# Where a rare branch's code lies, and when its flag is read: the softmax shift of a two-layer transformer kernel

## The chip, the core and the metric

One core of a Trainium2 chip runs the whole program in one launch. Its engines run their own instruction streams and meet at semaphores: TensorE (PE: matmuls; PEld: its weight loads), VectorE (DVE), ScalarE (ACT), GpSimd (POOL) and SyncE (SP), which issues transfers. The metric is the time of one execution on the device in microseconds, the median of the runs shown.

## What is computed

Two layers over x of 8 sequences of 512 tokens of 128. Each layer is x + attention, then a mixture of experts. Layer 0's attention has 16 heads of 8 with a rotary part; layer 1's is causal, with ternary weights and normalised queries and keys. Cut to what matters here:

```python
attn = softmax(einsum('bhqd,bhkd->bhqk', query, key) / scale)   # layer 1: q, kr, causal mask
out = einsum('bhqk,bhkd->bhqd', attn, value)
h = silu(xt @ w1[e].T) * (xt @ w3[e].T)                        # for each expert e
y = y + gate_e[:, None] * (h @ w2[e].T)                        # gates: the top 2 of 8 (layer 1: of 6)
```

The softmax needs each row's maximum subtracted only if a score could be too large for the exponential. A flag says whether a bound on the scores is small enough.

## The kernel before

A sequence of one layer is one piece of work, 16 pieces in all. Four stages handle a piece, one slot after the other: `prepare` (projections, keys, queries), `rounds` (attention), `gather` (output projection, router) and `experts`. In slot n piece n is prepared, piece n-1 goes through its rounds, n-2 is gathered and n-3 goes to the experts; there are 19 slots, 0 to 18. The rounds of slots 1 to 8 are of layer 0, those of 9 to 16 of layer 1.

A slot has 32 half rounds. TensorE starts an even one with `scores` of a round (L1032) and an odd one with `values` of the round before (L1061 is its matmul); ScalarE makes an exponential in each (L482). Behind that come the steps that a written plan puts there: `PLAN` for steady slots, by stage, and `SPECIAL` for slots 0 to 2, 8 to 10 and 16 to 18. Within a half round of `PLAN` the steps of `prepare` come before those of `gather` and `experts`. All engines follow the same plan in program order, each at its own pace. The steps here: `a_flag` (VectorE writes the flag of layer 0, L723), `a_shift` (the check of the flag), `f_choose0` to `f_choose2` (VectorE picks the two experts; L864 writes the gates in layer 0, L870 in layer 1), `f_gates` (TensorE transposes the gates, L1183), `x` (one expert: TensorE's L1175 to L1177 into banks A and B, ScalarE's tanh L537, VectorE's L877 and L883, GpSimd's L450 for the gate, TensorE's L1198 two experts later) and `x_last`. In layer 1 the flag is made once, in slot 1, from the gains.

`a_shift` is a step of TensorE and of VectorE. Both load the flag into a register (L1119, L741) and branch (L1121, L743). If the flag is 0, 64 maxima are taken of score products and added to the queries: an unrolled body, in place, some hundreds of instructions on each engine. If it is 1, as with these inputs, the two engines only count the semaphores up to where the body would have left them (L1141 on TensorE, L770 and L771 on VectorE). On TensorE, six waits surround the fork:

```python
pe.wait_ge(sems["queries_placed"], at("queries_placed", i, 16))  # the transfers of q_st, k_st
pe.wait_ge(sems["keys_placed"], at("keys_placed", i, 16))
...                                                              # the flag
pe.wait_ge(a_read, ...)                                          # every earlier use of bank A, B
pe.wait_ge(b_read, ...)
small = pe.value_load(flag[0:1, layer:layer + 1], min_val=0, max_val=1)
...                                                              # the fork
pe.wait_ge(sems["maxima_read"], at("maxima_read", i, 68))        # VectorE's last count, L770
```

The prepared keys and queries are used by the first scores of the next slot.

Of the kernel before, what the change touches and what calls it, by code (L numbers as in the profile page):

```python
# [23 lines left out]
ALU = mybir.AluOpType  # L24
ACT = mybir.ActivationFunctionType
AX = mybir.AxisListType.X

P = 128
# [38 lines left out]
    prepare=(  # L67
        {2: "a_stats", 5: "a_norm", 8: "a_turn", 9: "a_latent", 11: "a_rope_k", 12: "a_key",
         13: "a_split_k a_value", 15: "a_rope_q a_query", 19: "a_split_q", 21: "a_norms", 24: "a_peak",
         27: "a_flag", 31: "a_shift"},  # L70
        {1: "a_stats", 5: "a_norm", 7: "a_turn", 8: "a_qkv", 10: "a_square a_rms", 13: "a_rope a_gain",
         20: "a_transpose a_split_k", 21: "a_split_q", 31: "a_shift"}),
    gather=(
        {0: "f_out01", 3: "f_out23", 5: "f_turn", 6: "f_project", 7: "f_stats", 10: "f_norm", 13: "f_split",
         24: "f_logits f_scores", 26: "f_choose0 f_choose1", 30: "f_choose2", 31: "f_gates"},
# [60 lines left out]
def build(nc, t, out):  # L136
    ctx = ExitStack()
    with ctx:
# [170 lines left out]
        def run(numbers):  # L309
# [7 lines left out]
            def part(i, stage):  # L317

                return (numbers[i] - LAG[stage]) % 2
# [24 lines left out]
            with nc.Block() as block:  # L344
# [234 lines left out]
                def _(dve):  # L579
                    done = [0]  # L580

                    def step(ins):

                        done[0] += 1
                        ins.then_inc(sems["dve_step"], 1)
# [11 lines left out]
                    pending = []  # L597

                    def rstd(of):

# [134 lines left out]
                    def shift(i, layer):  # L735

                        if layer:
                            dve.wait_ge(sems["gain_flag_made"], 1)
                        else:
                            dve.wait_ge(sems["flag_made"], at("flag_made", i))  # L740
                        small = dve.value_load(flag[0:1, layer:layer + 1], min_val=0, max_val=1)  # L741
                        before = done[0]
                        with dve.If(small == 0):  # L743
                            link(V.memset(negm[:], 0.0))
                            n = 0
                            for g in range(GROUPS):
                                for hh in range(GH):
                                    for b in range(NT):
                                        n += 1
                                        dve.wait_ge(sems["maxima_full"], at("maxima_full", i, n))  # L750
                                        w = (b + 1) * P if layer else SEQ
                                        src = ps[:, AB + n % 2, 0:w]
                                        if layer:
                                            if n > 1:
                                                dve.wait_ge(sems["maxima_read"], at("maxima_read", i, n - 1))
                                            if b:
                                                step(V.tensor_copy(smax[:, 0:b * P], ps[:, AB + n % 2, 0:b * P]))
                                            link(V.tensor_tensor(smax[:, b * P:w], ps[:, AB + n % 2, b * P:w], causal[:],
                                                                 ALU.add))
                                            src = smax[:, 0:w]  # L760
                                        c = 32 * hh + PAD * HD
                                        V.tensor_reduce(negm[:, g, b, c:c + 1], src, AX, ALU.max, negate=True)\
                                            .then_inc(sems["maxima_read"], 1)
                            own = part(i, "prepare")
                            for g in range(GROUPS):
                                dve.wait_ge(sems["maxima_full"], at("maxima_full", i, 65 + g))
                                V.tensor_tensor(q_st[:, own, g, :], q_st[:, own, g, :], ps[:, AB + g % 2, :], ALU.add)\
                                    .then_inc(sems["maxima_read"], 1)
# [175 lines left out]
                    for n, now in enumerate(slots):  # L944
# [78 lines left out]
                                    add_mix(i, s["experts"])  # L1023
                        if now["rounds"] is not None:
                            copy_heads(n, now["rounds"], GROUPS - 1)


                @block.tensor
                def _(pe):
                    mm = nc.tensor.matmul  # L1030

                    def scores(i, layer, j):  # L1032
# [73 lines left out]

                    def shift(i, layer):

                        pe.wait_ge(sems["queries_placed"], at("queries_placed", i, 16))
                        pe.wait_ge(sems["keys_placed"], at("keys_placed", i, 16))  # L1110
                        if layer:
                            pe.wait_ge(sems["gain_flag_made"], 1)
                        else:
                            pe.wait_ge(sems["flag_made"], at("flag_made", i))

                        before = order[:order.index((i, ("a_shift", 0)))]
                        pe.wait_ge(a_read, sum("A" in USES.get(w[0], "") for _, w in before))
                        pe.wait_ge(b_read, sum("B" in USES.get(w[0], "") for _, w in before))
                        small = pe.value_load(flag[0:1, layer:layer + 1], min_val=0, max_val=1)  # L1119
                        own = part(i, "prepare")  # L1120
                        with pe.If(small == 0):  # L1121
                            n = 0
                            for g in range(GROUPS):
                                for hh in range(GH):
                                    for b in range(NT):
                                        n += 1
                                        if n > 2:
                                            pe.wait_ge(sems["maxima_read"], at("maxima_read", i, n - 2))
                                        w = (b + 1) * P if layer else SEQ
                                        head = slice(32 * hh, 32 * hh + 32)  # L1130
                                        mm(ps[:, AB + n % 2, 0:w], q_st[head, own, g, b * P:(b + 1) * P],
                                           k_st[head, own, g, 0:w], start=True, stop=True)\
                                            .then_inc(sems["maxima_full"], 1)
                            for g in range(GROUPS):
                                pe.wait_ge(sems["maxima_read"], at("maxima_read", i, 64 + max(0, g - 1)))
                                for b in range(NT):
                                    last = mm(ps[:, AB + g % 2, b * P:(b + 1) * P], negm[:, g, b, :], ident16[:],
                                              start=True, stop=True)
                                last.then_inc(sems["maxima_full"], 1)
# [69 lines left out]
                    for n, now in enumerate(slots):  # L1209
# [87 lines left out]
                                    gates_turn(i, s["gather"])  # L1297
                        if now["rounds"] is not None:
                            values(n, now["rounds"], ROUNDS - 1)

            clear_all()

# [92 lines left out]
```

## Time and profile before

| | |
|---|---|
| median of 3 runs | 1058.74 us (1058.17 to 1060.27) |
| the profiled execution's own time | 1057.68 us |
| its span, first to last instruction | 1055.9 us |
| TensorE busy | 920.8 us, 87% |
| VectorE busy | 697.9 us, 66% |
| ScalarE busy | 572.0 us, 54% |
| instruction packets on q8, on q14 | 63 (1.03 MB), 54 (0.44 MB) |

The profile is of one execution. Loads of registers, branches, waits and counts are done by an engine's sequencer and aren't in its busy time; in the views a sequencer is marked with a q (DVEq, PEldq).

### The profile page before, as it was taken

How to read it: one execution, taken by the hardware profiler on the slowest of the kernel's cores; microseconds unless marked ns; L12 is line 12 of the kernel's file. 1: busy time of each engine (PE TensorE's matmuls, PEld its weight loads, DVE VectorE, ACT ScalarE, POOL GpSimd, SP SyncE). 2: the span in 40 equal slices, each digit the busy share in tenths (PEclk: the TensorE clock that was granted, in tenths of full speed). 3: DMA queues.
4: the chain of work that ended last, by engine and by line, in shares of the span. 5: the costliest groups of instructions: out<-in, count | busy, mean ns of one | idle time of the engine just before them, and what ended most of it. 6: DMA issues, size and time to landing. Idle time of an engine off the chain costs nothing. (4 is left out here: it accounts for less than half of the span.)

```text
span 1055.9 us, 18153 instructions
## 1 busy us (share of the span) xinstructions
PE 920.8 (87%) x6643; PEld 443.6 (42%) x6651; DVE 697.9 (66%) x2088; ACT 572.0 (54%) x833; POOL 159.5 (15%) x132
## 2 busy tenths in 40 slices
PE   6587899899898999988889799898989888999965
PEld 2122234434344343443444445444444445454443
DVE  4665565675756667677368575776768595866576
ACT  2475866565756657666464263463636455554511
POOL 1100002113031120311102103020102011112110
PEclk8699999999999999999999899898989999999988
DMA  6220212211222112220322204022040403122200
GB/s 229 65 67 15 81 81 81 92 45 38 98 73 92 56 57 76 66 92 1 92 80 67 106 1 144 9 64 90 18 135 5 148 1 112 41 72 71 71 1 20
DMA packets 51761, 72.64 MB, mean 69 GB/s; under 512 B 3284, under 2 KB 49148, under 8 KB 49340
## 3 DMA queue, kind: packets, MB, share of 16 engines
q1 hardware_dynamic: 51356, 69.71, 20.3%
q10 hardware_dynamic: 288, 1.45, 0.4%
q8 instruction: 63, 1.03, 0.4%
q14 instruction: 54, 0.44, 0.1%
HBM read 53.90 MB, written 17.26 MB: 67 GB/s over the span
## 5 line engine op out<-in xcount | busy, mean ns | idle before, releaser
L482 ACT ACTIVATE prob<-ps 128x1024 f32<-128x1024 f32 (+3 forms) x512 | 423.8, 863 | 231.2 <-PE ps L1047 116.6
L1061 PE MATMUL ps<-prob,vals 128*32 128x512 f32 (+3 forms) x2048 | 240.0, 537 | 7.3 <-DVE o_sb L777 2.9
L1043 PE MATMUL ps<-q_st,k_st 32*128 32x512 f16 (+3 forms) x1024 | 149.4, 356 | 26.1 <-ACT prob L482 18.3
L877 DVE SCALAR_TENSOR_TENSOR work<-work,ps 128x512 f32<-128x512 f32 x136 | 93.4, 687 | 99.2 <-ACT work L537 98.5
L1198 PEld LDWEIGHTS ps<-down,work 128*128 128x128 f32 x1088 | 142.4, 196 | 23.4 <-DVEq L770 5.4
L537 ACT ACTIVATE work<-ps 128x512 f32<-128x512 f32 x136 | 81.4, 598 | 129.8 <-PE ps L1177 127.9
L1198 PE MATMUL ps<-down,work 128*128 128x128 f32 x1088 | 145.9, 281 | 5.5 <-DVEq L770 4.9
L450 POOL TENSOR_TENSOR work<-work 128x512 f32<-128x512 f32 x56 | 74.0, 1323 | 329.2 <-DVE work L883 311.0
L1175 PE MATMUL ps<-f_hi,up_hi 128*128 128x512 f16 x272 | 105.0, 386 | 17.1 <-DVE x_mix L808 6.7
L1043 PEld LDWEIGHTS ps<-q_st,k_st 32*128 32x128 f16 x1024 | 40.8, 91 | 184.2 <-ACT prob L482 101.9
L450 POOL TENSOR_TENSOR work<-work,gate_cols 128x512 f32<-128x512 f32 x50 | 65.5, 1311 | 277.2 <-DVE work L883 277.2
L1176 PE MATMUL ps<-f_lo,up_hi 128*128 128x512 f16 x272 | 103.5, 381 | 0.0
L883 DVE SCALAR_TENSOR_TENSOR work<-work,ps 128x512 f32<-128x512 f32 x136 | 93.6, 688 | 14.8 <-PE ps L1177 1.9
L1177 PE MATMUL ps<-f_hi,up_lo 128*128 128x512 f16 x272 | 103.3, 380 | 0.0
L1047 PE MATMUL ps<-identb,future 128*128 128x128 bf16 x512 | 75.3, 231 | 0.0
L777 DVE COPY o_sb<-ps 128x512 f32<-128x512 f32 x64 | 44.1, 688 | 44.6 <-PE ps L1061 44.3
L1061 PEld LDWEIGHTS ps<-prob,vals 128*32 128x32 f32 x2048 | 43.2, 109 | 56.9 <-issue 33.5
L1175 PEld LDWEIGHTS ps<-f_hi,up_hi 128*128 128x128 f16 x272 | 26.4, 97 | 85.4 <-issue 17.8
L1047 PEld LDWEIGHTS ps<-identb,future 128*128 128x128 bf16 x512 | 29.4, 98 | 41.5 <-issue 29.6
L1151 PE MATMUL ps<-first,o_sb 128*128 128x128 f32 x256 | 40.1, 308 | 7.3 <-DVE y_tok L784 2.7
L437 POOL TENSOR_TENSOR x_att<-x_in,second 128x512 f32<-128x512 f32 x8 | 12.4, 1555 | 198.7 <-DVE x_mix L804 109.5
L1177 PEld LDWEIGHTS ps<-f_hi,up_lo 128*128 128x128 f16 x272 | 26.7, 98 | 32.6 <-issue 0.7
(178 smaller groups left out, 935.9 us busy)
## 6 DMA issues: line engine op xcount, KB each, us to landing
k_st<-k_rows SPq DMA_DIRECT2D x16, 512.0 KB, 3.9
q_st<-q_rows SPq DMA_DIRECT2D x16, 512.0 KB, 3.9
work<-g_rows SPq DMA_DIRECT2D x4, 2048.0 KB, 7.5
gate_cols<-g_rows SPq DMA_DIRECT2D x4, 2048.0 KB, 7.5
work<-g_rows SPq DMA_DIRECT2D x4, 1536.0 KB, 6.6
gate_cols<-g_rows SPq DMA_DIRECT2D x3, 1536.0 KB, 6.4
k_rows<-khi SPq DMA_DIRECT2D x32, 128.0 KB, 2.4
q_rows<-qhi SPq DMA_DIRECT2D x32, 128.0 KB, 3.5
```

Of the source, the lines that this page charges most:

```text
L450: nc.gpsimd.tensor_tensor(v[:, k % 4, :], v[:, k % 4, :], gate_cols[part(i, "experts")][:, e, :], ALU.mult).then_inc(sems["v_gated"], 1)
L482: A(prob[:, j % 3, 2 * half:2 * half + 2, q0:SEQ], ps[:, 2 * half:2 * half + 2, q0:SEQ], ACT.Exp, scale=SCORE_SCALE[layer]).then_inc(sems[ ...
L537: A(th[:, k % 2, :], ps[:, AB, :], ACT.Tanh, scale=0.5 / WS).then_inc(sems["tanh_made"], 1)
L877: V.scalar_tensor_tensor(u[:, k % 2, :], th[:, k % 2, :], 1.0, ps[:, AB, :], ALU.add, ALU.mult).then_inc(a_read, 1)
L883: V.scalar_tensor_tensor(v[:, k % 4, :], u[:, k % 2, :], 0.5 / (WS * WS), ps[:, BB, :], ALU.mult, ALU.mult).then_inc(b_read, 1)
L1043: last = mm(ps[:, hh, q0:SEQ], k_st[head, own, g, kb * P:(kb + 1) * P], q_st[head, own, g, q0:SEQ], start=True, stop=not layer)
L1047: last = mm(ps[:, hh, q0:q0 + P], future[:], identb[:], start=False, stop=True)
L1061: last = mm(ps[32 * hh:32 * hh + 32, OB, q0:SEQ], vh, prob[:, j % 3, hh, q0:SEQ], start=kb == 0, stop=kb == NT - 1)
L1175: mm(ps[:, bank, :], hi, f_hi[n][:], start=True, stop=False)
L1176: mm(ps[:, bank, :], hi, f_lo[n][:], start=False, stop=False)
L1177: mm(ps[:, bank, :], lo, f_hi[n][:], start=False, stop=True).then_inc(full, 1)
L1198: done = mm(ps[:, LAST_BANKS[k] if whole else YB, b * P:(b + 1) * P], v[:, k % 4, b * P:(b + 1) * P], down[:, n * P:(n + 1) * P], start=wh ...
```

## The change

The body for a flag of 0 moves, on both engines, from its place in the program to behind the engine's last instruction. In place there remain the load, the branch, the counts of the quick side and a jump to the block that follows directly. At its end each engine's program jumps over the sixteen moved bodies. TensorE's waits for keys, queries and bank uses, and that for VectorE's last count, move into the body; the first scores of a slot wait for keys and queries instead. And `a_shift` moves in the plan: from half round 31 to 29 in slots 3 to 9, to 24 in slots 11 to 15; in slots 0, 1, 2 and 10 it stays at 31.

```diff
 PLAN prepare, layer 0:
-         27: "a_flag", 31: "a_shift"},
+         27: "a_flag", 29: "a_shift"},
 PLAN prepare, layer 1:
-         20: "a_transpose a_split_k", 21: "a_split_q", 31: "a_shift"}),
+         20: "a_transpose a_split_k", 21: "a_split_q", 24: "a_shift"}),
 SPECIAL, slot 8:
-        26: "a_transpose a_split_k", 28: "a_split_q x x", 29: "x", 30: "x_last", 31: "a_shift f_gates"},
+        26: "a_transpose a_split_k", 28: "a_split_q x x", 29: "a_shift x", 30: "x_last", 31: "f_gates"},
 SPECIAL, slot 9:
-        28: "x x", 29: "f_choose2 x", 30: "f_gates x x x", 31: "a_shift x_last"},
+        28: "x x", 29: "a_shift f_choose2 x", 30: "f_gates x x x", 31: "x_last"},
 VectorE, shift():
-                        before = done[0]
-                        with dve.If(small == 0):
...
-                        with dve.Else():
-                            dve.sem_inc(sems["maxima_read"], 68)
-                            dve.sem_inc(sems["dve_step"], done[0] - before)
+                        steps = shift_steps(layer)
+                        forked = nc.cur_bb
+                        dve.br_eq(small, 0, on_true=f"dve_slow{i}", on_false=f"dve_fast{i}")
+                        nc.switch_bb(f"dve_fast{i}", parent=forked)
+                        dve.sem_inc(sems["maxima_read"], 68)
+                        dve.sem_inc(sems["dve_step"], steps)
+                        dve.br(f"dve_go{i}")
+                        nc.switch_bb(f"dve_go{i}", parent=forked)
+                        shifts.append((i, layer, done[0], forked))
+                        done[0] += steps
 VectorE, end of its program:
+                    last = nc.cur_bb
+                    dve.br("dve_end")
+                    for i, layer, steps, forked in shifts:
+                        nc.switch_bb(f"dve_slow{i}", parent=forked)
+                        slow_shift(i, layer, steps)
+                        dve.br(f"dve_go{i}")
+                    nc.switch_bb("dve_end", parent=last)
 TensorE, scores():
+                        if j == 0:
+                            pe.wait_ge(sems["keys_placed"], at("keys_placed", i - 1, 16))
+                            pe.wait_ge(sems["queries_placed"], at("queries_placed", i - 1, 16))
 TensorE, shift():
-                        pe.wait_ge(sems["queries_placed"], at("queries_placed", i, 16))
-                        pe.wait_ge(sems["keys_placed"], at("keys_placed", i, 16))
...
-                        pe.wait_ge(a_read, sum("A" in USES.get(w[0], "") for _, w in before))
-                        pe.wait_ge(b_read, sum("B" in USES.get(w[0], "") for _, w in before))
                         small = pe.value_load(flag[0:1, layer:layer + 1], min_val=0, max_val=1)
+                        pe.br_eq(small, 0, on_true=f"pe_slow{i}", on_false=f"pe_fast{i}")
+                        nc.switch_bb(f"pe_fast{i}", parent=forked)
+                        pe.sem_inc(sems["maxima_full"], 68)
+                        pe.br(f"pe_go{i}")
...
-                        with pe.Else():
-                            pe.sem_inc(sems["maxima_full"], 68)
-                        pe.wait_ge(sems["maxima_read"], at("maxima_read", i, 68))
```

The bodies (`slow_shift`) are unchanged but for the waits that moved into TensorE's, and TensorE's program ends like VectorE's.

## Rows read from the trace of the kernel before

**Rows 1.** Waits of TensorE, 500 to 950 us: total, times, longest (us).
```profile
PE ps L1183 <- DVEq L770: 15.6, 6, 3.2
...
PE ps L1198 <- DVEq L770: 4.9, 1, 4.9
...
PE ps L1061 <- DVEq L770: 2.5, 1, 2.5
```

**Rows 2.** Lines of VectorE's branch and count, slots 12 and 2: duration ns, starts us.
```profile
L743 DVEq COMPARE_BRANCH  x1: 63/63/63, 774.1 to 774.1; - x1
...
L770 DVEq EVENT_SEMAPHORE  x1: 21/21/21, 776.9 to 776.9; - x1
...
L743 DVEq COMPARE_BRANCH  x1: 56/56/56, 129.7 to 129.7; - x1
...
L770 DVEq EVENT_SEMAPHORE  x1: 21/21/21, 130.2 to 130.2; - x1
```

**Rows 3.** DMA queues, 774 to 777 us: packets, MB, share.
```profile
q14 instruction: 1, 0.01, 0.9%
```

**Rows 4.** Windows of slots 4, 13, 14: length; PE, PEld, DVE, ACT, POOL busy; PEclk.
```profile
199.12:263.87 64.75, 60.61 (x413) 27.25 (x411) 43.05 (x120) 41.12 (x52) 11.91 (x9) 1.00 0.21 70
...
777.93:835.65 57.72, 51.73 (x422) 27.50 (x422) 41.10 (x129) 30.26 (x52) 8.72 (x7) 0.94 0.21 70
835.65:892.39 56.74, 50.10 (x421) 26.66 (x421) 41.05 (x129) 30.05 (x52) 8.72 (x7) 0.98 0.23 71
```

**Rows 5.** Windows of four stretches with a low granted clock (the figure after POOL).
```profile
776.91:783.74 6.83, 6.79 (x39) 4.12 (x40) 3.12 (x14) 3.65 (x5) 0.00 (x0) 0.50 0.42 148
834.94:838.35 3.41, 3.41 (x24) 1.93 (x18) 2.02 (x10) 1.94 (x3) 0.00 (x0) 0.50 0.16 49
524.33:527.74 3.41, 3.41 (x18) 0.69 (x10) 0.69 (x1) 0.83 (x2) 0.00 (x0) 0.50 0.31 84
...
892.97:899.80 6.83, 6.83 (x37) 4.00 (x36) 4.14 (x19) 3.51 (x4) 0.00 (x0) 0.50 0.72 234
```

**Rows 6.** Lines of TensorE's check: load and count in slot 4, all branches.
```profile
L1119 PEldq TENSOR_LOAD <-flag x1: 301/301/301, 259.2 to 259.2; - x1
...
L1141 PEldq EVENT_SEMAPHORE  x1: 51/51/51, 260.2 to 260.2; - x1
...
L1121 PEldq COMPARE_BRANCH  x16: 205/312/367, 36.2 to 945.6; - x16
```

**Rows 7.** Timeline of TensorE, slot 4, half rounds 29 to 31: start, length (us).
```profile
254.92 1.07 PE L1061 MATMUL ps<-prob,vals 128*32 128x512 f32 x8
255.91 0.39 PE L1175 MATMUL ps<-f_hi,up_hi 128*128 128x512 f16 x1
...
260.58 0.38 PE L1183 MATMUL ps<-first,gate 128*32 128x128 f32 x2 [0.96 <-DVE gate L864]
```

**Rows 8.** Timeline of VectorE in the same slot.
```profile
256.44 0.13 DVE L723 TENSOR_SCALAR flag<-norms 1x1 int32<-1x1 f32 x1
...
259.14 1.29 DVE L864 TENSOR_TENSOR gate<-r 128x32 f32<-128x32 f32 x1
```

**Rows 9.** Timeline of slot 12, half round 24.
```profile
761.47 0.09 PEld L1043 LDWEIGHTS ps<-q_st,k_st 32*128 32x128 f16 x2
...
761.92 0.38 PE L1175 MATMUL ps<-f_hi,up_hi 128*128 128x512 f16 x1
...
763.39 0.69 DVE L877 SCALAR_TENSOR_TENSOR work<-work,ps 128x512 f32<-128x512 f32 x1 [1.60 <-ACT work L537]
```

**Rows 10.** The block's end: line L344, 1040 to 1056 us.
```profile
L344 DVEq DRAIN  x1: 1045/1045/1045, 1051.6 to 1051.6; - x1
...
L344 SPq DRAIN  x1: 7/7/7, 1055.1 to 1055.1; - x1
```

**Rows 11.** Lines of the load of the flag and of the scores: first and last start.
```profile
L1119 PEldq TENSOR_LOAD <-flag x16: 298/302/495, 35.4 to 944.9; - x16
...
L1043 PE MATMUL ps<-q_st,k_st x1024: 224/384/605, 36.7 to 994.8; 32*128 32x512 f16 x107, 32*128 32x384 f16 x22, 32*128 32x256 f16 x21, 32*128 32x128 f16 x21
```

More of the change, by code:

```diff
@@ L597, in _ @@
                     pending = []
+                    shifts = []
                     def rstd(of):
@@ L741, in shift @@
                         small = dve.value_load(flag[0:1, layer:layer + 1], min_val=0, max_val=1)
-                        before = done[0]
-                        with dve.If(small == 0):
[L744 to L768, printed above, removed]
@@ new lines, in shift, with shift_steps, slow_shift @@
+                        dve.sem_inc(sems["dve_step"], steps)
[3 more added lines that the diff above has]
+                        done[0] += steps
+                    def shift_steps(layer):
+                        return 1 + GROUPS * GH * (2 * NT - 1 if layer else 0)
+                    def slow_shift(i, layer, steps):
+                        done[0] = steps
+                        link(V.memset(negm[:], 0.0))
+                        n = 0
+                        for g in range(GROUPS):
+                            for hh in range(GH):
+                                for b in range(NT):
+                                    n += 1
+                                    dve.wait_ge(sems["maxima_full"], at("maxima_full", i, n))
+                                    w = (b + 1) * P if layer else SEQ
+                                    src = ps[:, AB + n % 2, 0:w]
+                                    if layer:
+                                        if n > 1:
+                                            dve.wait_ge(sems["maxima_read"], at("maxima_read", i, n - 1))
+                                        if b:
+                                            step(V.tensor_copy(smax[:, 0:b * P], ps[:, AB + n % 2, 0:b * P]))
+                                        link(V.tensor_tensor(smax[:, b * P:w], ps[:, AB + n % 2, b * P:w], causal[:],
+                                                             ALU.add))
+                                        src = smax[:, 0:w]
+                                    c = 32 * hh + PAD * HD
+                                    V.tensor_reduce(negm[:, g, b, c:c + 1], src, AX, ALU.max, negate=True)\
+                                        .then_inc(sems["maxima_read"], 1)
+                        own = part(i, "prepare")
+                        for g in range(GROUPS):
+                            dve.wait_ge(sems["maxima_full"], at("maxima_full", i, 65 + g))
+                            V.tensor_tensor(q_st[:, own, g, :], q_st[:, own, g, :], ps[:, AB + g % 2, :], ALU.add)\
+                                .then_inc(sems["maxima_read"], 1)
+                        assert done[0] == steps + shift_steps(layer)
@@ L1030, in _ @@
                     mm = nc.tensor.matmul
+                    shifts = []
                     def scores(i, layer, j):
                         g, kb = divmod(j, NT)
+                        if j == 0:
+                            pe.wait_ge(sems["keys_placed"], at("keys_placed", i - 1, 16))
+                            pe.wait_ge(sems["queries_placed"], at("queries_placed", i - 1, 16))
                         own = part(i, "rounds")
@@ L1114, in shift, with slow_shift @@
                             pe.wait_ge(sems["flag_made"], at("flag_made", i))
+                        small = pe.value_load(flag[0:1, layer:layer + 1], min_val=0, max_val=1)
+                        forked = nc.cur_bb
+                        pe.br_eq(small, 0, on_true=f"pe_slow{i}", on_false=f"pe_fast{i}")
+                        nc.switch_bb(f"pe_fast{i}", parent=forked)
+                        pe.sem_inc(sems["maxima_full"], 68)
+                        pe.br(f"pe_go{i}")
+                        nc.switch_bb(f"pe_go{i}", parent=forked)
+                        shifts.append((i, layer, forked))
+                    def slow_shift(i, layer):
+                        pe.wait_ge(sems["queries_placed"], at("queries_placed", i, 16))
+                        pe.wait_ge(sems["keys_placed"], at("keys_placed", i, 16))
                         before = order[:order.index((i, ("a_shift", 0)))]
@@ L1118, in shift @@
                         pe.wait_ge(b_read, sum("B" in USES.get(w[0], "") for _, w in before))
-                        small = pe.value_load(flag[0:1, layer:layer + 1], min_val=0, max_val=1)
                         own = part(i, "prepare")
[L1121 to L1135, printed above, removed]
-                                for b in range(NT):
-                                    last = mm(ps[:, AB + g % 2, b * P:(b + 1) * P], negm[:, g, b, :], ident16[:],
-                                              start=True, stop=True)
-                                last.then_inc(sems["maxima_full"], 1)
@@ L1140, in shift @@
-                        with pe.Else():
-                            pe.sem_inc(sems["maxima_full"], 68)
+                        n = 0
+                        for g in range(GROUPS):
+                            for hh in range(GH):
+                                for b in range(NT):
+                                    n += 1
+                                    if n > 2:
+                                        pe.wait_ge(sems["maxima_read"], at("maxima_read", i, n - 2))
+                                    w = (b + 1) * P if layer else SEQ
+                                    head = slice(32 * hh, 32 * hh + 32)
+                                    mm(ps[:, AB + n % 2, 0:w], q_st[head, own, g, b * P:(b + 1) * P],
+                                       k_st[head, own, g, 0:w], start=True, stop=True)\
+                                        .then_inc(sems["maxima_full"], 1)
@@ L1142, in shift @@
+                        for g in range(GROUPS):
+                            pe.wait_ge(sems["maxima_read"], at("maxima_read", i, 64 + max(0, g - 1)))
+                            for b in range(NT):
+                                last = mm(ps[:, AB + g % 2, b * P:(b + 1) * P], negm[:, g, b, :], ident16[:],
+                                          start=True, stop=True)
+                            last.then_inc(sems["maxima_full"], 1)
                         pe.wait_ge(sems["maxima_read"], at("maxima_read", i, 68))
@@ L1299, in _ @@
                             values(n, now["rounds"], ROUNDS - 1)
+                    last = nc.cur_bb
+                    pe.br("pe_end")
+                    for i, layer, forked in shifts:
+                        nc.switch_bb(f"pe_slow{i}", parent=forked)
+                        slow_shift(i, layer)
+                        pe.br(f"pe_go{i}")
+                    nc.switch_bb("pe_end", parent=last)
             clear_all()
```

## The prediction

> **What bounds the kernel now.** I read the page first, then the stretches of single slots, then the waits of TensorE, then the lines of the fork itself.
>
> The page gives TensorE 87% busy, and the slots show that it is the bound. A steady slot of layer 0 lasts 64.75 us with 60.61 us of it busy at the full clock [rows 4]; a layer-1 slot lasts 57.72 us with 51.73 us busy [rows 4]. What holds TensorE longest in one piece is not work. From 500 us on it stands for 15.6 + 4.9 + 2.5 = 23.0 us in eight pieces waiting for L770, the count with which VectorE says that it has taken the quick side of the fork [rows 1]. The lines say why VectorE is late. In slot 12 the branch L743 starts at 774.1 and the count behind it comes at 776.9: 2.8 us for one instruction [rows 2]. In layer 0 the same step takes 129.7 to 130.2, half a microsecond [rows 2]. The branch itself takes 63 ns; the rest is the way to its target. The body that it jumps over is longer in layer 1, where most of its 64 maxima take three instructions and three waits, against one and one in layer 0. Within the stall of slot 12, between 774 and 777 us, one instruction packet of 0.01 MB arrives on q14 [rows 3].
>
> The Trainium skill (Runtime: NRT & Kernel Launch, Instruction fetch mechanics) says that a taken branch whose target lies beyond the few blocks held on chip must first fetch the block. The packet agrees with it; that the layer-0 jumps stay inside is my reading.
>
> Each of the long waits leaves something behind. After TensorE has stood for 2.5 us or more, its granted clock falls to 0.50, the lower of its two levels (1.2 GHz), for 3.41 or 6.83 us: seven times from 524.33 to 892.97, two of 3.41 and five of 6.83, 41.0 us [rows 5]. The waits of 0.96 us at the ends of the layer-0 slots leave the clock at 1.00 [rows 4, 7].
>
> **The change, part by part.** The sum is made against the profiled execution's own 1057.68 us (span 1055.9); the median of the runs shown is 1.06 us more, which I add at the end.
>
> 1. *The waits for L770 in slots 8 to 15.* With the body behind the end, the quick side follows the branch directly, so no far target is left on VectorE; and TensorE no longer waits for VectorE's count on the quick side. Minus 23.0 [rows 1].
>
> 2. *The clock behind them.* Slots 13 and 14 (from 777.93 and 835.65) do the same work. The first has 5.8 us of low clock at its front and 0.7 at its end, the second 2.7, and it is 0.98 us shorter: 0.26 us for each microsecond of low clock [rows 4, 5]. Half speed could cost at most 0.50, and at least nothing if other engines take over. Some 3 us of the 41 lie inside the waits counted already. 38 x 0.26 = 9.9, 38 x 0.50 = 19. I take 12, near the measured end. Minus 12, bounds 0 and 19.
>
> 3. *What TensorE's sequencer pays at the new place in layer 1.* Load, register work, branch and count run from 259.2 to the count at 260.2 (0.05 us long), 1.05 us in all [rows 6], of which the branch is 0.31 (205 to 367 ns) [rows 6]. Before, slots 11 to 15 paid this at their ends, inside the wait for L770. At half round 24 the sequencer is released by an exponential at the score load of 761.47, and the expert's first matmul starts at 761.92 [rows 9]. From 761.5 the fork lasts to 762.65, and that matmul starts about 0.8 late. What follows is dense TensorE work, so it counts in full: 5 x 0.8 = 4.0. If the untaken branch costs almost nothing, 0.5 each; nothing at all if the sequencer is far enough ahead. In slots 8 to 10 it runs behind 16 or more queued matmuls; I put 0.6 for the three. VectorE's own fork at half round 24 hides in its 1.60 us of waiting for the tanh before 763.39 [rows 9]. Plus 4.6, bounds 1 and 8.
>
> 4. *Layer 0, slots 3 to 7, half round 29.* Here the check is moved ahead of work that the flag has not caught up with. In program order VectorE makes the flag (half round 27) after the two choices and the expert of half round 26; the flag instruction runs 256.44 to 256.57 [rows 8]. TensorE is ahead: the expert of half round 29, which in the new order stands behind the check, starts at 255.91, right behind the values that run 254.92 to 256.0 [rows 7]. In the new order TensorE waits until about 256.6, then pays 1.05 us, and starts that expert at 257.7: 1.75 us late. Does the end of the slot give it back? Its wait of 0.96 us before the gates' transposition is for the gates, L864 [rows 7], which runs 259.14 to 260.43 behind that same expert's VectorE work [rows 8]; it moves with it. The fork that leaves half round 31 was hidden in that wait (count at 260.2, gates at 260.43) [rows 6, 8], so its leaving gives nothing. 5 x 1.75 = 8.8. Below: 1.5 each if the untaken branch is free, 7.5. Above: 2.1 each, 10.5.
>
> 5. *The clock in layer 0.* TensorE then stands from 256.0 to 257.7, 1.7 us: longer than 0.96, which leaves the clock alone, shorter than the 2.5 and more that lowered it. I count two falls in five at 1.5 us, between 0.26 and 0.50 of 3.41 us. Plus 3, bounds 0 and 8.5.
>
> 6. *Slots 0 and 2.* In slot 0 TensorE's load waits until 35.4 for the queries, and the first scores follow at 36.7 [rows 11]; with the fork done while the queries travel, 1.3 is gained. The new wait in front of the first scores, for keys and queries, then ends at the same 35.4 and costs nothing further; in later slots both have landed before TensorE comes there. In slot 2 the choices stand behind VectorE's branch (129.7 to 130.2) [rows 2]: 0.4. Some is lost again in slot 1, which has waits of its own. Minus 1.5, bounds 0 and 3.
>
> 7. *The end.* VectorE's program now has one far jump, over all sixteen bodies to its end. VectorE's drain starts at 1051.6, SyncE's only at 1055.1, after the last store [rows 10]. A jump of 2.8 us ends at 1054.4, in the store's shadow: 0. At the longest wait's 4.9 us it would end at 1056.5 and cost 1.4. TensorE makes the same jump, after its own last work.
>
> [...]
>
> Sum: -23.0 - 12 + 4.6 + 8.8 + 3 - 1.5 + 0 = -20.1. 1057.7 - 20.1 = 1037.6; with the 1.06 of the median, **1038.5 us**. Its own range, from the bounds of 2 to 6 that are not likely all at one end: 1031 to 1046.
>
> **Rivals.**
> *The late flag is hidden* (4 and 5 fall away). It would need the expert of half round 29 to start late without the slot's end moving. For it: 4.1 us of TensorE's slot are idle [rows 4]. Against it: the only long piece, 0.96 us, moves along. 1038.5 - 11.8 = 1026.7.
> *The clock is not won back* (2 falls away), because VectorE's and ScalarE's chain behind the output projection takes over at the front of layer-1 slots. Against it: the shorter slot of rows 4. 1050.5.
> *The jump stays*: the fork reaches the quick side by a jump that still fetches. Then VectorE stalls 2.8 us at half round 24; TensorE doesn't wait for its count any more, and 1.60 us of idle hide part [rows 9], so some 1.3 us in each of seven slots: 1038.5 + 9 = 1047.5.
> *Slower*: TensorE's fork fetches. Place: each of its sixteen branches, which today take at most 0.37 us [rows 6]. From 20.1 / 16 = 1.3 us each on the gain is gone; at VectorE's 2.8 it is 1038.5 + 45 = 1083. For it: the program's order changes for TensorE too. Against it: its branch jumps over a longer body today than it would, without a stall.
>
> **How the numbers follow.** My forecast 0.62, hidden flag 0.16, clock not won back 0.08, jump stays 0.08, slower 0.06. The range 1026 to 1048 takes in the forecast, the hidden flag and the jump that stays; outside it lie the clock, the slow fork and the tails. No change (within 0.2%, 2.1 us, about what a measurement of this kernel can tell) would need the cases against to meet: 0.02. Faster by more than 0.2%: 0.93. Slower: 0.05.
>
> **What the profile after would show.** Right: no wait for the count above 1 us after 500 us; the clock at 1.00 at the fronts of slots 9 to 15; layer-1 slots near 54 us; in layer 0 a new wait of 1.7 us for the flag ahead of the expert at half round 29 and slots near 66.5 us; one jump of VectorE at the end that ends ahead of SyncE's drain. Wrong: layer-0 slots still at 64.7, or a low clock in layer 1 without a long wait ahead of it, or TensorE's branch above 0.4 us.

## The result, and the profile after

| | before | after |
|---|---|---|
| median, same chip | 1058.45 us (1058.15 to 1060.27) | 1026.55 us (1023.65 to 1027.92) |
| the profiled execution | 1057.68, span 1055.9 | 1026.51, span 1024.5 |
| TensorE busy | 920.8 us, 87% | 904.5 us, 88% |

The ratio is 0.9692, with a 95% interval of 0.9668 to 0.9715: 32.6 us less than 1058.45. Forecast were 20.1 us, with a median of 1038.5. The time lies at the low edge of the range of 1026 to 1048, which was drawn to take in two rivals, and below the forecast's own range of 1031 to 1046.

A slot is cut from its first score matmul to the next slot's. Lengths in us, from the two traces; the last column is the difference of the sums.

| slots | before | after | difference |
|---|---|---|---|
| 0 | 36.75 | 32.68 | -4.07 |
| 1, 2 | 46.73, 50.88 | 47.40, 49.14 | -1.07 |
| 3 to 7 | 64.73 to 64.76 | 66.14 to 66.20 | +7.15 |
| 8, 9, 10 | 68.08, 68.84, 67.39 | 64.45, 61.84, 64.82 | -13.20 |
| 11 to 15 | 57.84, 57.71, 57.72, 56.74, 55.41 | 52.89, 52.90, 52.80, 54.28, 52.83 | -19.72 |
| 16 to the end | 108.08 | 107.65 | -0.43 |

The sum is -31.3, the difference of the spans 31.4. First the waits of TensorE from 480 to 930 us, as in [rows 1] (total, times, longest):

```profile
PE ps L1070 <- ACT prob L482: 7.5, 25, 0.5
PE ps L1209 <- DVE x_mix L824: 6.2, 5, 2.4
...
PE ps L1108 <- DVE work L893: 1.7, 1, 1.7
```

No wait for VectorE's count is left. The 2.4 us of the second row is one wait in slot 14 for a sum (0.96 in its neighbours); that slot is 1.4 us longer than they are. Such a wait stands in slot 14 of most traces here, at 1.3 to 2.5 us (1.38 in the kernel before). The windows of a layer-0 slot and two layer-1 slots, columns as in [rows 4]:

```profile
195.42:261.58 66.16, 60.78 (x412) 27.30 (x408) 43.04 (x120) 41.23 (x52) 11.87 (x9) 1.00 0.21 69
704.06:756.96 52.90, 49.15 (x421) 26.13 (x421) 41.02 (x129) 30.19 (x53) 8.72 (x7) 1.00 0.24 76
756.96:809.76 52.80, 49.18 (x422) 26.13 (x422) 41.00 (x129) 30.20 (x53) 8.72 (x7) 1.00 0.25 76
...
604.78:608.19 3.41, 3.41 (x18) 1.15 (x16) 0.97 (x2) 2.37 (x4) 0.00 (x0) 0.50 0.00 0
```

The layer-1 slots now run at a granted clock of 1.00 from end to end, with the same 421 or 422 matmuls in 2.6 us less of TensorE's busy time than slot 13 before [rows 4]. The last row is the one low stretch left between 500 and 950 us, behind the wait of 1.7 us for L893. The kernel before had one at the same work, 3.42 us from 613.07 on, which isn't among the seven of the prediction. The fork itself, VectorE's branch and count and TensorE's branch over all sixteen checks (ns, then first and last start), and then the end of the programs:

```profile
L745 DVEq COMPARE_BRANCH  x16: 43/43/50, 28.3 to 904.1; - x16
...
L747 DVEq EVENT_SEMAPHORE  x16: 21/21/21, 28.4 to 904.2; - x16
...
L1142 PEldq COMPARE_BRANCH  x16: 63/63/89, 28.3 to 904.2; - x16
...
L1043 DVEq COMPARE_BRANCH  x1: 51/51/51, 1020.3 to 1020.3; - x1
...
L344 DVEq DRAIN  x1: 57/57/57, 1023.3 to 1023.3; - x1
...
L344 SPq DRAIN  x1: 7/7/7, 1023.8 to 1023.8; - x1
```

VectorE's count follows its branch within 0.1 us at all sixteen checks, where it took 2.8 in slot 12 [rows 2]. TensorE's branch takes 63 ns where the taken one took 312 [rows 6]. VectorE's one far jump left, from 1020.3 to 1023.3, ends 0.5 us ahead of SyncE's drain. TensorE's far jump at its end (L1335, from 1013.3) took 3.38 us. The page counts 55 packets of instructions on q8 and 36 on q14, where there were 63 and 54:

```profile
q8 instruction: 55, 0.90, 0.4%
q14 instruction: 36, 0.29, 0.1%
```

The Trainium skill (Runtime: NRT & Kernel Launch, Instruction fetch mechanics) lets a taken branch beyond the blocks held on chip wait for a fetch. The trace agrees in both directions: with the far targets gone the 2.8 us are gone, and the one jump of VectorE that is still far takes 3.0 us with one packet on q14 within it. The length of the body doesn't tell by itself which jumps are dear, though. In the kernel before the check of slot 15 jumps over a body of the same code as that of slot 14, and its count came after half a microsecond:

```profile
L743 DVEq COMPARE_BRANCH  x1: 63/63/63, 946.6 to 946.6; - x1
...
L770 DVEq EVENT_SEMAPHORE  x1: 21/21/21, 947.2 to 947.2; - x1
```

The other seven checks of layer 1 took 2.8 to 4.9 us. Why this one was cheap isn't shown.

Last, TensorE at the check in layer 0, slot 4 (start, length; in brackets the idle time before and for what), to be held against [rows 7]:

```profile
251.20 1.07 PE L1088 MATMUL ps<-prob,vals 128*32 128x512 f32 x8
253.78 0.38 PE L1209 MATMUL ps<-f_hi,up_hi 128*128 128x512 f16 x1 [1.52 <-DVE flag L724]
...
258.29 0.38 PE L1217 MATMUL ps<-first,gate 128*32 128x128 f32 x2 [0.84 <-DVE gate L880]
```

The wait for the late flag is there, 1.52 us, and the wait for the gates moved along with it: 0.84, where 0.96 stood. It gave back a tenth of a microsecond.

### The profile page after: what moved, and what is told of

Same layout as the page of the kernel before. It is cut to its first block and busy times, and to the rows that moved or that the text cites. A ratio compares the mean times of both kernels' runs of the same rounds, so it can differ in the third digit from the quotient of the medians.

```text
span 1024.5 us, 18144 instructions
## 1 busy us (share of the span) xinstructions
PE 904.5 (88%) x6651; PEld 435.6 (43%) x6651; DVE 697.1 (68%) x2088; ACT 572.2 (56%) x833; POOL 159.5 (16%) x132
## 5 line engine op out<-in xcount | busy, mean ns | idle before, releaser
L1088 PE MATMUL ps<-prob,vals 128*32 128x512 f32 (+3 forms) x2048 | 235.7, 532 | 4.6 <-DVE o_sb L793 2.9
L1070 PE MATMUL ps<-q_st,k_st 32*128 32x512 f16 (+3 forms) x1024 | 145.3, 349 | 25.6 <-ACT prob L482 19.0
L893 DVE SCALAR_TENSOR_TENSOR work<-work,ps 128x512 f32<-128x512 f32 x136 | 93.4, 687 | 107.8 <-ACT work L537 107.0
L1074 PE MATMUL ps<-identb,future 128*128 128x128 bf16 x512 | 73.1, 224 | 0.0
L1185 PE MATMUL ps<-first,o_sb 128*128 128x128 f32 x256 | 34.3, 277 | 8.6 <-DVE y_tok L800 4.1
```

Of the source, the lines that this page charges most:

```text
L893: V.scalar_tensor_tensor(u[:, k % 2, :], th[:, k % 2, :], 1.0, ps[:, AB, :], ALU.add, ALU.mult).then_inc(a_read, 1)
L1070: last = mm(ps[:, hh, q0:SEQ], k_st[head, own, g, kb * P:(kb + 1) * P], q_st[head, own, g, q0:SEQ], start=True, stop=not layer)
L1074: last = mm(ps[:, hh, q0:q0 + P], future[:], identb[:], start=False, stop=True)
L1088: last = mm(ps[32 * hh:32 * hh + 32, OB, q0:SEQ], vh, prob[:, j % 3, hh, q0:SEQ], start=kb == 0, stop=kb == NT - 1)
```

## Experiments

Four kernels change the half round of the check or of the flag, beside a common run of the kernel before (median 1059.58).

**The layer-0 check back at half round 31; layer 1's stays at 24.**
```diff
-         27: "a_flag", 29: "a_shift"},
+         27: "a_flag", 31: "a_shift"},
```


> The changed kernel with the check of layer 0 back at half round 31 in slots 3 to 7; layer 1 as changed. Theory (the check stands ahead of its flag): the five slots go from 66.17 to 64.74 us, 7.2 us in all, so about 1019.4 us against 1026.5, and the wait of 1.5 us for the flag is gone. Rival (the slots are longer for another reason, the fork itself or the moved waits): 1024 to 1027, and the slots stay near 66.

Measured: 1019.91 us (1017.68 to 1024.83), ratio 0.9636 (0.9605 to 0.9667). Its windows of slot 5 and slot 12:

```profile
258.86:323.60 64.74, 60.60 (x412) 27.23 (x410) 43.05 (x120) 41.11 (x52) 11.89 (x9) 1.00 0.22 70
696.98:749.82 52.84, 49.16 (x421) 26.15 (x421) 41.04 (x129) 30.20 (x53) 8.71 (x7) 1.00 0.24 76
```

The five slots of layer 0 are back at the length that they had before. The early check costs 66.17 - 64.74 = 1.43 us in each.

**The check at 30.**
```diff
-         27: "a_flag", 29: "a_shift"},
+         27: "a_flag", 30: "a_shift"},
```


> The same with the check of layer 0 at half round 30, behind the expert and ahead of the choice's last part. Theory of the late flag: the flag is a whole expert old by then, so no wait for it; VectorE's check of 0.8 us comes ahead of the choice that the gates wait for, though, so up to 0.4 us a slot may be lost against half round 31: 1019 to 1022. Rival: as at 29, 1026.

Measured: 1025.57 us (1019.47 to 1027.36), 0.9672 (0.9639 to 0.9705). Layer-0 slots take 64.97, so the step from 29 to 30 is worth 1.2 of the 1.43. The median doesn't show it: it lies above what was expected and near the rival's 1026. The trace of the profiled execution gives two reasons, both outside the change:

```profile
12.33:19.15 6.82, 6.04 (x8) 2.10 (x8) 1.31 (x2) 0.69 (x1) 0.00 (x0) 0.54 0.80 276
588.60:601.60 13.00, 12.31 (x64) 4.64 (x64) 10.01 (x48) 4.13 (x7) 0.61 (x1) 0.50 0.00 0
```

In the first row the granted clock is 0.54 while the first projections run; in the run before this one, with the same code at that place, it is 1.00, and 14 matmuls pass instead of 8:

```profile
12.33:19.15 6.82, 6.04 (x14) 2.43 (x14) 3.65 (x6) 1.36 (x3) 0.00 (x0) 1.00 0.78 274
```

Slot 1 starts at 35.54 in the one, at 32.80 in the other. The second row lies in a stretch of 13.65 us of low clock in slot 10, which is 67.24 us long here and 64.78 there.

**The flag made earlier, the check left at 29.**
```diff
-         27: "a_flag", 29: "a_shift"},
+         25: "a_flag", 29: "a_shift"},
```


> The check of layer 0 stays at half round 29, but the flag is made at half round 25 instead of 27, ahead of VectorE's two choices and the expert. Theory of the late flag: by the trace VectorE is then some 5 us ahead with it; TensorE's check costs 0 to 0.4 us a slot: 1019 to 1022. Rival (the place in TensorE's program costs, whenever the flag comes): 1024 to 1027.

Measured: 1025.97 us (1019.68 to 1029.94), 0.969 (0.9649 to 0.973). The median misses its expectation and lies in the rival's, but the slots decide between the two:

```profile
259.03:323.76 64.73, 60.65 (x411) 27.24 (x410) 43.06 (x120) 41.11 (x52) 11.89 (x9) 1.00 0.22 70
```

With the flag two half rounds earlier a check at 29 costs nothing. It is the lateness of the flag that costs, not the place of the check. Slot 10 took 68.37 us in this trace, with 17 us of low clock, where the first of these kernels had 64.78.

**The bodies moved, the plan as before.**
```diff
-         27: "a_flag", 29: "a_shift"},
+         27: "a_flag", 31: "a_shift"},
...
-         20: "a_transpose a_split_k", 21: "a_split_q", 24: "a_shift"}),
+         20: "a_transpose a_split_k", 21: "a_split_q", 31: "a_shift"}),
...
```
(and in slots 8 and 9 likewise.)

> Only the bodies and waits moved; the check at half round 31 everywhere, as before the change. Theory: nearly all of the gain is the far jump of VectorE and the low clock that followed TensorE's wait for it; without the moves in the plan layer 0 keeps its 64.7 us slots, layer 1 pays 0 to 0.5 us a slot for the check at its end: 1018 to 1023. Rival (the earlier check is worth something of its own, in layer 1 above all): 1026 to 1035.

Measured: 1022.46 us (1017.34 to 1028.12), 0.965 (0.9609 to 0.969).

```profile
261.67:326.42 64.75, 60.61 (x413) 27.23 (x411) 43.07 (x120) 41.10 (x52) 11.88 (x9) 1.00 0.21 70
756.20:808.67 52.47, 49.03 (x421) 26.12 (x421) 41.03 (x129) 30.18 (x53) 8.70 (x7) 1.00 0.24 76
```

All of the gain comes from the moved bodies and waits; by the slots the moves in the plan only cost. The earlier check in layer 1 costs 52.84 - 52.47 = 0.37 us in a slot, about 1.9 in five.

The next four share a run of the kernel before with a median of 1059.24. **The bodies in place again, everything else as changed.**
```diff
-                        pe.br_eq(small, 0, on_true=f"pe_slow{i}", on_false=f"pe_fast{i}")
...
+                        with pe.If(small == 0):
+                            slow_shift(i, layer)
+                        with pe.Else():
+                            pe.sem_inc(sems["maxima_full"], 68)
```
(and the same on VectorE.)

> The changed kernel with the bodies back at their forks; plan and waits as changed. Theory (the far jump of VectorE is what makes the waits, and TensorE's taken branch costs more than an untaken one): VectorE stalls 2.8 us at half round 24 in layer 1, of which nearly 2 us of waiting for the tanh hide most; TensorE's branch goes from 0.06 to 0.31 us; together 0.5 to 1.5 us a layer-1 slot and 0.3 in layer 0: 1031 to 1040. Rival (once TensorE no longer waits for the count, the place of the code is of no account): 1024 to 1028.

Measured: 1050.2 us (1041.67 to 1053.71), 0.9916 (0.9884 to 0.9948); the profiled execution is the fastest of them. VectorE in slot 12 at half round 24, and its window of slot 9:

```profile
757.87 0.69 DVE L891 SCALAR_TENSOR_TENSOR work<-work,ps 128x512 f32<-128x512 f32 x1 [3.33 <-issue]
...
526.92:592.73 65.81, 59.02 (x463) 31.40 (x463) 42.05 (x127) 31.60 (x55) 10.76 (x9) 0.97 0.29 102
714.62:768.52 53.90, 49.34 (x421) 26.05 (x421) 40.95 (x129) 30.18 (x53) 8.70 (x7) 1.00 0.25 75
```

That is outside both expectations. VectorE's jump is back: 3.33 us idle, 1.3 more than the 2.03 in the changed kernel, and the page counts 63 and 54 packets again. In slots 12 and 13 that is 1.0 us each, since TensorE no longer waits for the count. In slots 9 and 11 it is 4: there TensorE waits for other work of VectorE, and the clock falls to 0.50 behind each wait for 3.4 us.

```profile
PE ps L1205 <- DVE work L897: 2.3, 1, 2.3
...
PE ps L1173 <- DVE o_sb L791: 2.0, 1, 2.0
```

This trace is 15.3 us longer than that of the changed kernel, and the median is 24 us above. The execution at the median had a mean granted clock of 0.973, the profiled one 0.981; by an estimate from the two it had some 17 us more of the low clock. Where isn't traced.

With the bodies in place the waits taken away give about a quarter of the gain (0.0084 of 0.0308 by the ratios), and the place of the code carries the rest. Bodies that move while TensorE still waits for the count were not run, so what the moved waits add to moved bodies isn't shown.

**The stall put back without the jump.** On the kernel with only the bodies moved, VectorE makes four additions of two tables at half round 31 of slots 8 to 14, and TensorE waits for them.
```diff
+                        for _ in range(3):
+                            link(V.tensor_tensor(smax[:], cosT, sinT, ALU.add))
+                        V.tensor_tensor(smax[:], cosT, sinT, ALU.add).then_inc(sems["stalled"], 1)
...
+                        pe.wait_ge(sems["stalled"], at("stalled", i, stalls[i]))
```


> The bodies-only kernel with a stall put back by work: in slots 8 to 14, at half round 31 behind the check, VectorE adds two tables four times (about 2.9 us), and TensorE waits for that. The four additions are extra work. Theory (a long wait costs its length and then the low clock): the seven slots grow by 4.5 to 5 us, as they shrank by the change: 1022.5 + 33 = 1055. Rival (only the wait itself costs): 7 x 2.9 = 20, so 1043.

Measured: 1057.97 us (1052.18 to 1063.54), 0.9993 (0.9964 to 1.0022). The whole gain is gone. Its waits of TensorE from 455 to 900 us, a steady slot, and the stretch behind a wait:

```profile
PE ps L1238 <- DVE smax L762: 16.4, 5, 3.7
...
PE ps L1253 <- DVE smax L762: 4.1, 1, 4.1
...
PE ps L1101 <- DVE smax L762: 2.5, 1, 2.5
...
720.09:778.13 58.04, 51.70 (x422) 27.46 (x422) 43.87 (x133) 30.26 (x52) 8.72 (x7) 0.94 0.22 69
...
776.83:783.66 6.83, 6.51 (x38) 3.84 (x39) 3.38 (x15) 3.37 (x5) 0.00 (x0) 0.50 0.50 142
```

Seven waits of 23.0 us in all bring back the low clock behind six of them; behind the first, 2.88 us in slot 8, it stayed at 1.00. Slots 11 to 14 take 58.0 to 58.6 us, where the kernel before took 56.7 to 57.8. A slot grows from 52.47 to 58.04, 5.6 us, of which the wait is 3.3; the rest, 2.3, comes with 6.8 us of low clock. That the totals agree so well is partly chance: the stretch behind the wait of 4.1 us lasted 23.9 us here and 6.83 before.

**The same stall in two halves**, two additions each at half rounds 24 and 31.
```diff
-         20: "a_transpose a_split_k", 21: "a_split_q", 31: "a_shift a_stall"}),
+         20: "a_transpose a_split_k", 21: "a_split_q", 24: "a_stall", 31: "a_shift a_stall"}),
```


> The same extra work in two parts of two additions, one at half round 24 and one at 31. Theory (two waits of 1.2 to 1.5 us leave the clock high): the slots grow by the waits alone, 2.4 to 3 us each, 17 to 21 in all: 1040 to 1044. Rival (the sum of the waiting counts, not the length of one): as with the whole stall, 1055.

Measured: 1051.38 us (1049.47 to 1053.23), 0.9926 (0.9901 to 0.9951). That is outside what was expected: in slots 8 to 10 four of the halves became waits of 2.7 us, and behind all four the clock fell. The steady slots tell more. Slots 12 and 13 both have waits of 1.09 and 1.85 us:

```profile
714.94:770.79 55.85, 49.41 (x421) 26.08 (x421) 43.67 (x133) 30.19 (x53) 8.70 (x7) 1.00 0.23 72
770.79:828.59 57.80, 52.14 (x421) 27.62 (x421) 43.86 (x133) 30.25 (x53) 8.71 (x7) 0.94 0.22 70
...
771.51:778.33 6.82, 6.82 (x36) 3.94 (x34) 4.34 (x19) 3.51 (x4) 0.00 (x0) 0.50 0.75 235
```

The second has 6.82 us of low clock and is 1.95 us longer: 0.29 us for each microsecond. The prediction had 0.26, from slots 13 and 14 before. The second of those waited 3.18 us for L770 and the first 2.98; without these 0.20 us its rows give 0.31.

**The check left out on both engines**; only the wait for the flag remains, and the quick side is taken whatever the flag.
```diff
-                        small = pe.value_load(flag[0:1, layer:layer + 1], min_val=0, max_val=1)
...
-                        pe.br_eq(small, 0, on_true=f"pe_slow{i}", on_false=f"pe_fast{i}")
```


> The floor of the check: load, branch and bodies left out on both engines, the counts kept, so the kernel takes the quick side whatever the flag. Theory (the check costs nearly nothing at half round 31, 1.43 us a slot in layer 0 at 29 and 0.4 in layer 1 at 24): as the bodies-only kernel within its spread, 1019 to 1022.5, layer-0 slots at 64.7 and layer-1 slots near 52.4 us. Rival (each check costs the 0.8 us of its sequencer steps wherever it stands): 16 x 0.8 = 13 below the bodies-only kernel, 1009.

Measured: 1026.24 us (1023.08 to 1030.12), 0.9673 (0.9636 to 0.971). TensorE's wait in layer 0 and a layer-1 slot:

```profile
PE ps L1188 <- DVE flag L724: 2.9, 4, 0.7
...
759.41:811.89 52.48, 49.05 (x423) 26.15 (x422) 41.00 (x129) 30.21 (x53) 8.72 (x7) 1.00 0.25 76
```

A layer-0 slot takes 65.4 us in three cases of five (65.56 and 65.73 in the others): of the 1.43 us, some 0.66 is the flag's lateness and 0.77 the load, register work and branch behind it. A layer-1 slot takes the 52.47 of a check at half round 31, so a check there costs nothing and one at 24 about 0.4. The median lies above what was expected and is no better than that of the changed kernel; in the profiled execution slot 0 had the low clock (35.81), and two layer-1 slots had waits of 2.75 and 2.32 us for a sum. The rival's 1009 is far off.

Next, with a median of 1058.87 of the kernel before: **the bodies moved, the plan's check as before, and the last choice of layer 0 one half round sooner**, which the wait for the gates points to; beside it the kernel without the latter once more.
```diff
-          24: "f_logits f_scores", 26: "f_choose0 f_choose1", 30: "f_choose2", 31: "f_gates"},
+          24: "f_logits f_scores", 26: "f_choose0 f_choose1", 29: "f_choose2", 31: "f_gates"},
```


> A version that may beat both: the bodies-only kernel, with the last part of layer 0's choice moved from half round 30 to 29, ahead of the expert, where VectorE waits about 1 us for the tanh. The wait of 0.96 us for the gates at the end of slots 3 to 7 should go. Theory (these slots are bound by TensorE, so what TensorE doesn't wait is won): 64.74 to 63.8 us a slot, 4.8 in all, about 1017 to 1019. Rival (GpSimd's work on the same memory holds the gates' multiplication as long there, and the expert behind it comes late): 1021 to 1024.

> The bodies-only kernel once more, beside the one above and for the spread: the same code, so layer-0 slots at 64.7 and layer-1 slots near 52.5 us again, while the length up to the first scores and the slot from about 582 us may differ with the clock's falls. Theory (these differences are chance): the median lies within 3 us of 1022.5. Rival (the first run of it was one of a kind): outside that.

Measured: 1018.04 us (1013.22 to 1018.54), 0.9621 (0.9577 to 0.9665), against 1024.7 (1021.49 to 1025.81), 0.9687 (0.9643 to 0.9731). A layer-0 slot of the first, and its gates:

```profile
256.71:320.38 63.67, 60.50 (x412) 27.35 (x410) 42.88 (x120) 40.98 (x52) 11.88 (x9) 1.00 0.22 71
...
317.02 0.38 PE L1217 MATMUL ps<-first,gate 128*32 128x128 f32 x2
```

The gates' transposition now has no wait, the slots are 1.07 us shorter (64.74 in the second), and this is the lowest median of the study, though its interval overlaps that of the first experiment.

Last, the change once more and the first experiment once more, on one chip (before: 1059.04), since the medians of the kernels stood closer than their slots.

> The change as it is, once more, beside the next run: the two differ in one number of the plan, the half round of layer 0's check (29 here, 31 there). By the slots of the traces so far (66.17 against 64.73 us in each of five slots) this kernel is 7.2 us slower than the next. The medians so far stand closer: 1026.6 here, 1019.9 to 1024.7 for the kernels without that cost. If the slots are the whole difference: about 1026 here, 6 to 8 us above the next. If the 1.43 us of a slot come back later in ways that the slots of one profile don't show: less than 3 us between them.

> The plan's layer-0 check at half round 31, layer 1's at 24 as in the change. If the slots are the whole difference: about 1019.5, 6 to 8 us below the run before this one. If they are not: 1023 or more, within 3 us of it.

Measured: 1027.44 us (1026.32 to 1034.09), 0.9703 (0.9661 to 0.9746), and 1022.64 us (1017.94 to 1025.15), 0.9641 (0.9599 to 0.9682). The medians are 4.8 us apart, between the two expectations, and the intervals of the ratios overlap. The slots of layer 0 differ by the same 7.1 as before (66.16 against 64.74); in the second profile 5.0 us of it were lost again in slot 10 (68.34 against 63.32), and 3.2 gained in slots 1 and 11. With both measurements of each kernel together, 10 and 12 executions, the medians are 1027.0 and 1020.4: 6.6 apart. The 7 us stand in the layer-0 slots of every trace of the two kernels; a single median of these kernels is uncertain by some 3 us.

## Why the prediction missed, step by step

The signs held, and the mechanisms but for term 5, which didn't set in; the sum was 11 us short, nearly all to one side. One more microsecond is the 1.06 added for the median: the changed kernel's median lies on its profiled execution. (With it the sum gives 1038.7, not 1038.5.) Against the profiled execution:

| term | forecast | found |
|---|---|---|
| 1 the waits for the count | -23.0 | -23.0 |
| 2 the clock behind them | -12 | -12.3, what is left over |
| 3 the earlier check in layer 1 | +4.6 | +1.9 |
| 4 the check ahead of the flag in layer 0 | +8.8 | +7.15 |
| 5 the clock in layer 0 | +3 | 0 |
| 6 slots 0 to 2 | -1.5 | -5.1, of it 3.2 by chance |
| 7 the far jump at the end | 0 | 0 |

**1 and 2** came out as forecast. From slot 8 on the program is 33.35 us shorter; less the 23.0 of waits, and with the 1.9 of term 3 added back, 12.3 is left for the clock, which isn't measured by itself. The stall put back without a jump took the whole gain again, and the two slots of the halved stall priced the low clock at 0.29 per microsecond, beside the 0.26 used. The rival by which the clock isn't won back is out.

**The step that failed is the price of the earlier check, terms 3, 4 and 5: 16.4 forecast, 9.05 found.** Term 5 was the largest miss, 3.0. I counted two falls of the clock in five for waits of 1.7 us, from rows that only had 0.96 and 2.5 us and more; five waits of 1.50 to 1.54 left the clock at 1.00, and five more in the second profile of the changed kernel. The trace before had waits between the two, which no row showed. One is that ahead of the low stretch at 613.07:

```profile
PE ps L1081 <- DVE work L877: 1.7, 1, 1.7
```

Waits of 1.87 us in slot 1 and 1.90 in slot 2 came with the low clock too; waits of 1.38, 1.40 and 1.82 us didn't. So that trace left the count open. Term 3 was 2.7 too dear. It charged five slots with 0.8 of the whole fork's 1.05 us (its rows give 0.6 to 0.7: 762.65 at the latest, less 761.92), and the fork's branch was the taken one of 0.31. The untaken one takes 0.06, and 0.37 was left; that the sequencer does part of the rest while matmuls are still queued is my reading. In slots 8 to 10 no cost is seen: 61.84 in slot 9 with the check at either place. Term 4 was 1.65 too dear, mostly for the same branch: 1.43 in each slot, just under the 1.5 that the text named as the lower bound. What it said of its course, the late flag, the check behind it, the gates moving along, is in the trace as described.

**6.** Slot 0 is 4.07 shorter, but not by the change alone. The same window, from 12.33 to 19.15 us, before and after (the granted clock is the figure after POOL):

```profile
12.33:19.15 6.82, 6.04 (x8) 2.07 (x7) 1.50 (x2) 0.69 (x1) 0.00 (x0) 0.50 0.80 271
...
12.33:19.15 6.82, 6.04 (x14) 2.40 (x14) 3.68 (x6) 1.40 (x3) 0.00 (x0) 1.00 0.81 279
```

Three other kernels with the same code in that slot as the changed one had the low clock there too, and their slot 0 took 35.54 to 36.07, 35.86 on the mean: 0.9 of gain against 36.75. The other 3.2 belong to the execution, as far as one trace of the kernel before can tell. Without them slots 0 to 2 give -2.0. That this lies near the forecast is luck, for the parts differ: 0.9 in slot 0 where 1.3 stood, 1.74 in slot 2 where 0.4 stood, and 0.67 lost in slot 1. In slot 2 the wait for the gates went from 1.90 to 1.44 us, and the low clock that came with it is gone.

**7** was right, narrowly: the jump took 3.0 us and had 0.5 to spare.

**The rivals.** The late flag hidden stood at 1026.7, and that is nearly the time measured; yet its mechanism is refuted, since the slots of layer 0 grew by 1.43 us each, and the kernel that differs by that growth alone is 6.6 us faster. That the jump stays was tested by putting the bodies back: 1.0 us in a steady slot, where 1.3 was forecast, but 15 us in the profiled execution, 8 of it in slots 9 and 11, where it made waits that lowered the clock, and 24 by the medians. Of TensorE's sixteen branches none took more than 89 ns.

## What to carry to other kernels

A rare unrolled body can cost through the jump over it, even when it never runs: look for a branch whose next instruction comes microseconds later, and move the body behind the end of the program. A check that only loads and branches was nearly free here, 0 to 0.4 us, where its flag was made early; it becomes dear where its flag is made late, so move the flag ahead of it or leave the check where it was. A wait of TensorE for some 3 us is to be priced with the clock that may fall behind it, here 5.6 us for 3.3.

## What was not expected

Equal waits don't lower the clock equally. The wait of 1.85 us stood at the ends of slots 11 to 14 of the halved stall; after the first the clock stayed at 1.00, after the next three it was 0.50 for 6.82, 3.41 and 3.41 us. In the changed kernel five waits of 1.50 to 1.54 us lowered nothing, one of 1.69 us did, and one of 2.36 us in slot 14 didn't. In the second profile of the same kernel that wait in slot 14 lasted 2.43 us and 3.41 us of low clock came with it; the slot took 55.71 us instead of 54.28, some 0.4 us for each microsecond of low clock. Waits of 2.75 us (the check left out, slot 12) and 2.88 us (the whole stall, slot 8) left the clock at 1.00, so the 2.5 us that the prediction read as enough aren't always. What tells them apart is open.

All these kernels spread more between executions than the first measurement of the kernel before (1058.2 to 1060.3): that kernel itself went from 1051.9 to 1068.2 later on. Longer executions of a kernel mostly had a lower mean clock; with only the bodies moved 1017.3 us went with 0.983 and 1028.1 with 0.972. In the traces of the new kernels the front of the program (32.7 to 33.1 or 35.5 to 36.1 us), slot 10 (63.3 to 68.4), and single layer-1 slots with a longer wait for a sum (1.3 to 2.8 us instead of 0.96) vary with the same code. Together they hide some 5 us, so a slot's length decided here what a single median could not.
